# First attention by pairs of units, its first jobs in fp32, on eight cores

### Which function is being tuned?

```python
# layer 0: self-attention over x (16,128,256), channels first; ctx has the same shape
h = Wq[i] @ x[:, :, s:e] + Wi[i] @ ctx[:, :, s:e]      # i = 0, 1: each half of the positions has its weights
q, k, v = split(h)                                     # 16 heads of 64
prob = softmax((q + r_w_bias) . k / 8)
x = norm(Wo @ (prob . v) + bo + x)
# two layers of cross-attention to ctx, 16 heads of 128, with one more key and value (bias_k, bias_v)
for ly in (1, 2):
    x = x + cross_attention(layer_norm(x), ctx)
return x + gelu(layer_norm(x) @ w_fc1 + b_fc1) @ w_fc2 + b_fc2
```

### What was edited?

- The first attention goes by pairs: scores of both units, weighted sums of both units of the pair before, two projections, transposes of both units, further projections and the output product. Scores and transposes of a unit share two banks (`pair_bank`).
- GpSimd normalises both heads of each unit; VectorE only takes the reciprocals.
- The first four projections (`k0`, `q0` of two pairs) read the raw weights, x and u in fp32, with no split; four value projections move between and behind the first scores, and the two value pieces of the first half have their low part made by VectorE alone.
- The warm-up has 7 matmuls, and 5 more stand inside the first job.
- `scale_offset` makes the high half straight from the bank, ahead of the full one; at the end of the last layer the weighted sum of the last head comes one step earlier.
- The load of the context and of the first output biases is later.

```diff
+SPLIT_AHEAD = [("v0", 0, 0)]
+DVE_ALONE = [("v0", 0, 0), ("v0", 0, 1)]
+SPLIT_SELF = [([("v0", 0, 1)], [], [("qk", 2), ("wo0",)]), ([("qk", 3)], [], [("v0", 1, 0)]),
+              ([], [("qk", 4)], [("v0", 1, 1)]), ([], [("qk", 5)], [("qk", 6)]), ([], [], [("qk", 7)]), ([], [], [("kv", 0, 0)]),
+              ([], [("kv", 0, 1)], [("kv", 0, 2)]), ([], [("kv", 0, 3)], [])]
-WARM_UPS, WARM_NORM, WARM_TRANSPOSED = 9, 9, 5
+WARM_UPS, WARM_LOAD, WARM_NORM, WARM_TRANSPOSED = 7, 5, 9, 3
+AHEAD = [("k0", 0), ("q0", 0), ("k0", 1), ("q0", 1)]
+SELF_JOBS = [([("v0", 0, 0, 0), ("v0", 0, 0, 1)], [("v0", 0, 1, 0), ("v0", 0, 1, 1)], [("k0", 2)]),
+             ([], [("q0", 2), ("k0", 3)], [("v0", 1, 0, 0)]),
+             ([], [("q0", 3), ("v0", 1, 0, 1)], [("k0", 4)]),
+             ([], [("q0", 4), ("v0", 1, 1, 0)], [("k0", 5)]),
+             ([], [("q0", 5), ("k0", 6)], [("v0", 1, 1, 1)]),
+             ([], [("q0", 6), ("k0", 7)], []),
+             ([], [("q0", 7), FILL[0][0]], []),
+             ([], [FILL[0][1], FILL[0][2]], [])]
...
+        def pair_bank(s, x):
+
+            return (SB, TB)[s % 2][x]
...
 # GpSimd
-            for s in range(UNITS):
-                p, b = divmod(s, 2)
-                for piece in SPLIT_SELF.get(s, []):
+            for p, (early, middle, late) in enumerate(SPLIT_SELF):
+                for piece in early + middle:
                     split(piece)
-
-                pool.wait_ge(rec0_done, 2 * s + 2)
-
-                pool.wait_ge(normA_done, s + 1)
-                factor = rsum[1][:, b, :].rearrange("p (i o) -> p i o", o=1).to_broadcast([P, 2, L])
-                pool.tensor_tensor(probs[1][b][:], probs[1][b][:], factor, ALU.mult).then_inc(normB_done, 1)
...
+                for b in range(B):
+                    s = B * p + b
+
+                    for x, done in enumerate((normA_done, normB_done)):
+                        pool.wait_ge(rec0_done, 2 * s + x + 1)
+                        factor = rsum[x][:, b, :].rearrange("p (i o) -> p i o", o=1).to_broadcast([P, 2, L])
+                        pool.tensor_tensor(probs[x][b][:], probs[x][b][:], factor, ALU.mult).then_inc(done, 1)
+                for piece in late:
+                    split(piece)
...
 # ScalarE
+            for p in range(PAIRS):
+                (early, middle, late), (between, inner, outer) = SPLIT_SELF[p], SELF_JOBS[p]
+                for piece in early + middle:
+                    split(piece)
+                exps0(2 * p)
+                for job in between:
+                    evac(job)
+                exps0(2 * p + 1)
+                evac(inner[0])
+                if p:
+                    av_high(p - 1)
+                evac(inner[1])
+                pt_b(2 * p)
+                pt_b(2 * p + 1)
+                for piece in late:
+                    split(piece)
+                for job in outer:
+                    evac(job)
...
 # VectorE
+            for p in range(PAIRS):
+                (early, middle, late), (_, inner, outer) = SPLIT_SELF[p], SELF_JOBS[p]
+                maxima0(2 * p)
+                if p:
+                    maxima0(2 * p + 1)
+                for piece in early:
+                    split(piece)
+                norm0(2 * p)
+                if p == 0:
+                    maxima0(1)
+                for piece in middle:
+                    split(piece)
+                norm0(2 * p + 1)
+                evac(inner[0])
+                if p:
+                    av_low(p - 1)
+                pt_a(2 * p)
+                pt_a(2 * p + 1)
+                evac(inner[1])
+                for piece in late:
+                    split(piece)
+                for job in outer:
+                    evac(job)
...
 # TensorE
+            def project_direct(job):
+
+                n, piece = JOB[job], piece_of(job)
+                bank, w = bank_of(n), direct[DIRECT.index(piece)]
+                pe.wait_ge(direct_in[DIRECT.index(piece)], 16)
+                for src, moving in enumerate((X, u_raw)):
+                    if n == 0:
+                        pe.wait_ge((x_in, u_in)[src], 16)
+                    for c in range(2):
+                        cut = slice(256 * c + P * src, 256 * c + P * src + P)
+                        ins = pe.matmul(bank[:, 256 * c:256 * c + 256], w[:, cut], moving[:, :, P * c:P * c + P],
+                                        start=src == 0 and c == 0, stop=src == 1, skip_group_check=True)
+                    if n == 0 and src == 0:
+
+                        keep_warm(WARM_LOAD)
+                ins.then_inc(proj_done, 1)
...
-            for s in range(UNITS):
-                p, b = divmod(s, 2)
-                scores0(s)
-                for job in SELF_STEPS[s][:1]:
+            for p, (between, inner, outer) in enumerate(SELF_JOBS):
+                scores0(2 * p)
+                for job in between:
                     project(job)
-                if s:
-                    transposes0(s - 1)
-                if p >= 1:
-                    weighted0(s - 2)
-                for job in SELF_STEPS[s][1:]:
+                scores0(2 * p + 1)
+                if p:
+                    weighted0(2 * p - 2)
+                    weighted0(2 * p - 1)
+                if p == CONTEXT_PAIR + 1:
+                    pe.wait_ge(c_lo_ready, 1)
+                for job in inner:
                     project(job)
-                if b == 0 and p >= 2:
-                    out_product0(p - 2)
...
+                transposes0(2 * p)
+                transposes0(2 * p + 1)
+                for job in outer if p > 1 else []:
+                    project(job)
+                if p:
+                    out_product0(p - 1)
+                for job in outer if p <= 1 else []:
+                    project(job)
...
-                    head_values(ly, h)
+                    if ly < LAYERS - 1 or h < H + 2:
+                        head_values(ly, h)
+                    if ly == LAYERS - 1 and h == H + 1:
+                        head_values(ly, h + 1)
```

More of the change, by code:

```diff
@@ L66 @@
 STEPS = H + 4
-PIECES = SPLIT_AHEAD + in_steps(SPLIT_SELF, UNITS) + SPLIT_BRIDGE + in_steps(SPLIT_CROSS[0], STEPS) + SPLIT_BETWEEN
-PIECES += in_steps(SPLIT_CROSS[1], STEPS)
+RING = SPLIT_AHEAD + [piece for parts in SPLIT_SELF for part in parts for piece in part] + SPLIT_BRIDGE
+RING += in_steps(SPLIT_CROSS[0], STEPS) + SPLIT_BETWEEN + in_steps(SPLIT_CROSS[1], STEPS)
+PIECES = DIRECT + RING
 WHOLE = [piece for piece in PIECES if piece not in HALVES]
-NUMBER = {piece: i for i, piece in enumerate(PIECES)}
+NUMBER = {piece: i for i, piece in enumerate(RING)}
 HELD = ("wo0", "qo")
-SHORT = [x for x in PIECES if x[0] not in HELD]
-LONG = [x for x in PIECES if x[0] in HELD]
+SHORT = [x for x in RING if x[0] not in HELD]
+LONG = [x for x in RING if x[0] in HELD]
 CROSS_PIECES = in_steps(SPLIT_CROSS[0], STEPS) + in_steps(SPLIT_CROSS[1], STEPS)
 RAW_SLOTS, SHORT_SLOTS, LONG_SLOTS = 4, 5, 4
-WARM_UPS, WARM_NORM, WARM_TRANSPOSED = 9, 9, 5
+WARM_UPS, WARM_LOAD, WARM_NORM, WARM_TRANSPOSED = 7, 5, 9, 3
 HI_ACT = 1024
@@ L82, in lo_dve, with pooled @@
 def lo_dve(piece):
+    if piece in DVE_ALONE:
+        return PIECE
     return LO_DVE_CROSS if piece in CROSS_PIECES else LO_DVE
+def pooled(count):
+    return sum(piece not in DVE_ALONE for piece in RING[:count])
 def columns(piece, count=PIECE):
@@ L95 @@
 FILL = [[(kind, ly, j) for j in range(H // 2) for kind in "KV"] for ly in range(LAYERS)]
[L96 to L108, removed]
+AHEAD = [("k0", 0), ("q0", 0), ("k0", 1), ("q0", 1)]
+SELF_JOBS = [([("v0", 0, 0, 0), ("v0", 0, 0, 1)], [("v0", 0, 1, 0), ("v0", 0, 1, 1)], [("k0", 2)]),
[5 rows of a table added]
+             ([], [("q0", 7), FILL[0][0]], []),
+             ([], [FILL[0][1], FILL[0][2]], [])]
+SHIFT_PAIR = 2
 NEXT_SHIFT = [0, 5]
-CONTEXT_STEP = 11
+CONTEXT_PAIR = 5
 BRIDGE = FILL[0][3:13]
@@ L120, in cross_jobs @@
     return found + ([CROSS_FILL[ly][h]] if h in CROSS_FILL[ly] else [])
-JOBS = AHEAD + [job for step in SELF_STEPS for job in step] + BRIDGE
+JOBS = AHEAD + [job for parts in SELF_JOBS for part in parts for job in part] + BRIDGE
 JOBS += [job for h in range(STEPS) for job in cross_jobs(0, h)] + BETWEEN
@@ L211, in build @@
         k_sb, v_sb = sb("k_sb", [P, H, B, P + 1]), sb("v_sb", [P, B, 2048])
+        direct = [v_sb[:, 1, 512 * i:512 * i + 512] for i in range(len(DIRECT))]
         q_sb = [from_spare(B, P) for _ in range(2)]
@@ L232, in build @@
         shift_in = [sem(f"shift_in{i}") for i in range(2)]
+        direct_in = [sem(f"direct_in{i}") for i in range(len(DIRECT))]
         (x_in, u_in, small_in, ctx_in, out_bias_in, stored, const, split_hi_act, split_hi_dve, split_lo_dve, split_lo_pool,
@@ L302, in wait_split @@
             eng.wait_ge(split_lo_dve, NUMBER[piece] + 1)
-            if LO_DVE < PIECE:
-                eng.wait_ge(split_lo_pool, NUMBER[piece] + 1)
+            if piece not in DVE_ALONE:
```

(131 more changed lines are left out.)

23 lines of the change are left out of this document (8 added, 15 removed).

### What did one profiled run look like?

How to read it: one execution, slowest core, us unless ns; L and a number is a source line. 1 busy time by engine, 2 the same in 40 slices (tenths; PEclk the granted TensorE clock), 3 DMA queues, 4 the chain that set the end, 5 groups by cost and what they waited for, 6 DMA issues and landing times.

```text
span 254.0 us, 5708 instructions; the slowest of 8 cores (252.5 to 254.0 us)
## 1 busy us (share of the span) xinstructions
PE 244.1 (96%) x1966; PEld 220.6 (87%) x1966; DVE 175.7 (69%) x385; ACT 189.5 (75%) x493; POOL 107.7 (42%) x114
## 2 busy tenths in 40 slices
PE   6499999999999999999999999999999999999895
PEld 6488877887787878788999999999999999998895
DVE  1367886869576987558766776976965699965631
ACT  4369986879586897574887878986678899965480
POOL 2275464343143545324474344652268365730100
PEclk9689999999999999999999999999999999999999
DMA  5897344632202224071385334374253457900001
GB/s 142 253 237 239 108 141 131 93 100 83 85 1 85 83 83 143 26 252 55 122 240 165 135 123 144 101 208 129 99 190 110 141 166 210 80 5 0 3 1 41
DMA packets 10076, 30.18 MB, mean 119 GB/s; under 512 B 1120, under 2 KB 2880, under 8 KB 10048
## 3 DMA queue, kind: packets, MB, share of 16 engines
q1 hardware_dynamic: 9616, 28.25, 38.3%
q10 hardware_dynamic: 432, 1.57, 2.5%
HBM read 29.54 MB, written 0.28 MB: 117 GB/s over the span
## 4 chain that ended last, share of the span: by engine, by line
PE 84%; DVE 6%; ACT 4%; DMA 3%; issue 2%; SPq 0%; POOL 0%; ACTq 0%
PE bank L153 18%; PE bank L155 15%; PE bank L154 15%; PE bank L1010 6%; PE bank L980 6%; PE bank L995 5%; PE bank L1055 5%; PE bank L1136 5%; PE bank L1046 3%; DMA u_raw<-in_u 3%; ACT v_sb L648 1%; PE bank L1182 1%; DVE short_lo L710 1%; PE bank L1188 1%; PE bank L1183 1%
## 5 line engine op out<-in xcount | busy, mean ns | idle before, releaser
L424 POOL TENSOR_TENSOR short_lo<-raw,short_hi 128x576 fp32r<-128x576 f32 (+2 forms) x34 | 45.0, 1325 | 49.2 <-ACT short_hi L497 46.8
L497 ACT ACTIVATE short_hi<-raw 128x1024 fp32r<-128x1024 f32 (+1 forms) x34 | 34.4, 1011 | 0.9 <-DMA raw<-in_w_halves 0.9
L447 POOL TENSOR_TENSOR v_sb<-v_sb,c_rsum 128x256 f32<-128x256 f32 x32 | 19.6, 611 | 31.8 <-DVE c_rsum L793 31.8
L710 DVE TENSOR_TENSOR short_lo<-raw,short_hi 128x448 fp32r<-128x448 f32 (+2 forms) x34 | 30.0, 882 | 3.9 <-ACT short_hi L497 3.9
L460 POOL TENSOR_TENSOR pB<-pB,rsumB 128x512 f32<-128x512 f32 x16 | 17.0, 1060 | 34.8 <-DVE pA L829 34.8
L648 ACT ACTIVATE v_sb<-bank,c_nmax 128x129 f32<-128x129 f32 x64 | 23.1, 367 | 8.7 <-DVE c_nmax L886 8.2
L424 POOL TENSOR_TENSOR long_lo<-raw,long_hi 128x384 fp32r<-128x384 f32 (+1 forms) x17 | 20.4, 1202 | 8.3 <-ACT long_hi L497 8.1
L589 ACT ACTIVATE pA<-bank,nmaxA 128x256 f32<-128x256 f32 x32 | 14.9, 472 | 9.4 <-DVE nmaxA L816 9.1
L153 PE MATMUL bank<-q0h,long_hi 128*128 128x256 f32 x64 | 20.6, 322 | 0.4 <-DVE v_sb L735 0.4
L883 DVE COPY v_sb<-bank 128x256 f32<-128x256 f32 x32 | 13.6, 425 | 10.0 <-PE bank L1046 8.9
L1136 PE MATMUL bank<-k_sb,v_sb 128*128 128x129 f32 x128 | 19.9, 277 | 0.2
(11 more groups left out here) (162 smaller groups left out, 878.7 us busy)
## 6 DMA issues: line engine op xcount, KB each, us to landing
raw<-in_w SPq DMA_DIRECT2D x47, 512.0 KB, 4.0
raw<-in_w_halves SPq DMA_DIRECT2D x4, 256.0 KB, 5.8
v_sb<-shift_dram ACTq DMA_DIRECT2D x2, 512.0 KB, 5.5
u_raw<-in_out_biases SPq DMA_DIRECT2D x6, 128.0 KB, 9.0
shift<-shift_dram SPq DMA_DIRECT2D x1, 512.0 KB, 6.9
shift<-shift_dram ACTq DMA_DIRECT2D x1, 512.0 KB, 6.4
X<-in_x SPq DMA_DIRECT2D x1, 256.0 KB, 2.7
u_raw<-in_u SPq DMA_DIRECT2D x1, 256.0 KB, 6.6
```

The source lines that it names most:

```text
L424: pool.tensor_tensor(lo[:, cut], raw_of(piece)[:, cut], hi[:, cut].bitcast(F32), ALU.subtract).then_inc(split_lo_pool, 1)
L447: pool.tensor_tensor(cp[i][:, :, 0:P], cp[i][:, :, 0:P], factor, ALU.mult).then_inc(norm_done, 1)
L497: act.activation(hi[:, cut], raw_of(piece)[:, cut], ACT.Copy).then_inc(split_hi_act, 1)
L710: dve.tensor_tensor(lo[:, cut], raw_of(piece)[:, cut], hi[:, cut].bitcast(F32), ALU.subtract).then_inc(split_lo_dve, 1)
```

### What were the times without the change?

| what | value |
|---|---|
| median of 3 runs | 255.83 us (255.68 to 256.21) |
| the profiled execution's own time, its span | 255.84 us, 254.0 us |
| TensorE matmul busy | 244.1 us, 96% |
| VectorE, ScalarE, GpSimd busy | 175.7, 189.5, 107.7 us |
| chain that ended last, TensorE's share | 84% |
| TensorE busy from 30 to 50 us, 50 to 70, 70 to 90 | 20.00 us each |
| TensorE busy from 225 to 240 us, 240 to 254 | 13.98 us, 11.42 us |
| granted clock of TensorE from 0 to 8 us, 8 to 14, 14 to 18, 18 to 30 | 1.00, 0.50, 0.90, 1.00 |
| TensorE's longest wait up to 100 us | 3.3 us, for the low part of u |

### Did it help?

The edit cost 3.6% of the run time.

| | before | with the change |
|---|---|---|
| median | 255.75 us (255.45 to 256.21) | 265.10 us |
| runs compared | 255.45, 255.68, 255.83, 256.21 us | 264.69, 265.00, 265.19 us |
| ratio | | 1.0358 (95% interval 1.0343 to 1.0372) |
| start of the matmul of the means, that ends the first attention | 109.7 us | 118.2 us |
| from there to the end of the span | 144.3 us | 144.4 us |

The forecast was 251.0 us with a range of 248.5 to 254.0. In some runs a few cores are slower at a lower granted clock (here the fourth, 279.43 us, with cores 6 and 7 at 0.874 and the others at 0.969 to 0.987): such runs are left out of every ratio, and out of the medians where they would move them by more than 0.2 us. All of the loss lies ahead of 118.2 us: the rest takes as long as before, on all eight cores (144.2 to 144.5 us before, 144.3 to 144.6 after).

The account below looks back on a forecast made before the run. TensorE was taken to bound the first attention: 255.8 - 5.9 (tiling) - 0.5 (start) - 0.4 (end) + 2.0 (added waits) = 251.0 us. The range was 248.5 to 254.0 us.

Parts of the forecast that it names:

- TensorE bounds the kernel where the change acts: First attention: TensorE is busy in all 20.00 us of each 20 us stretch, so only its work and new waits count.
- short last pairs: Last pairs have no third projection; with ScalarE's splits before the exponentials, 0.3 us a pair, 2 us in all, was added.
- Fewer changes of tiling: First attention: 58 tiling changes on TensorE become 27; 31 at 0.19 us each save 5.9 us.
- The start: Start: fp32 jobs need only u, not its low part, so TensorE resumes 1.4 us earlier; 0.5 us kept as saving.
- GpSimd's four normalisations are mostly hidden: Each pair's transposes need four GpSimd normalisations, 1.06 us each, 4.2 us in a row, mostly hidden behind TensorE's work.
- The clock: At the start: if the clock stayed up there, 2 us more would be saved; not counted in the sum.
- The end: Ahead of the MLP: one conversion fewer, saving 0.4 us.
- The strongest way to the other side: GpSimd's splits stretch its normalisations; second unit's transposes wait 1 us or more in eight pairs: 257 us; no separate chance.

### Why was the prediction wrong?

The kernel became slower by 9.3 us, from 255.75 to 265.10 us, where 4.8 us less was forecast. The main cause of the outcome is where two weight splits stand in program order. In the first two pairs, the split of the piece that the last projection of the pair reads comes behind the copies of the transposes on ScalarE and VectorE, and behind the normalisations on GpSimd; TensorE's next job is the one that reads it, so it waits 3.6 and 2.9 us, and around the end of each wait its granted clock fell to 0.50 for some 3 us. With nothing but these two splits placed ahead of the normalisations, the kernel took 257.47 us, 7.6 us less than with the change.

- **"TensorE bounds the kernel where the change acts."** True of the kernel before, whose TensorE is busy all the time from 18 to 109.7 us. It was carried over to the changed kernel without following each projection back to its split. This is the step that failed: all new waits together were put at 2 us, as splits "before the exponentials" and short last pairs at 0.3 us a pair (2.4 us for eight pairs), and the sum had no term for a split that stands behind the transposes and ahead of the job that needs it. In its place the runs showed 6.5 us of waits and an estimated 3.2 us of half clock. The chain that sets them is the copy of a transpose (0.6 us), ScalarE's split (1.05) and GpSimd's low part (1.8).
- **Fewer changes of tiling, 31 at 0.19 us, 5.9 us.** This held where it can be read. In a pair with equal jobs and no wait, four changes less gave 0.72 us, 0.18 us each, both in the changed kernel (9.75 to 9.03 us) and in the kernel in which most new waits were taken out (11.14 to 10.42 us). The rows of the kernel before show where the time of one change goes: about 0.1 us more ahead of the first matmul of the new tiling and 0.1 us more behind it (starts 0.31 and 0.22 us apart, where 0.22 and 0.12 are usual).
- **The start, 0.5 us.** Mis-sized on the good side. The 0.5 us were the author's estimate of what is left of the 1.4, and no run shows them; what the runs showed in their place is about 1.3 us. On the slowest core the first scores began at 16.25 us and not at 18.85, in spite of the dearer fp32 products (14 matmuls of 256 columns from 10.04 to 16.25 us, 0.44 us each, where three fp32r passes take 3 x 0.12: in the kernel before they start at 15.06, 15.17 and 15.29 us). Two value projections (2.8 us) had moved behind that point and one q0 projection (1.5 us) ahead of it, which leaves about 1.3 us of the 2.6. The granted clock from 8 to 14 us was 1.00, where it had been 0.50 before, and TensorE's longest idle time ahead of it was 1.5 us, not 3.3. So the clock did stay up, but the 2 us more that the forecast had named for that case did not come on this core. It waited for its first weight piece, and the five warm-up matmuls inside the first job then ran until 10.04 us, though u had landed by 6.99 us. On the other seven cores of the changed kernel the first matmul on u began at 6.87 to 7.87 us and the first scores at 13.22 to 14.62 us (17.35 to 18.31 before).
- **GpSimd's four normalisations are mostly hidden.** Too good. In the kernel with the splits mended, the transposes waited 4.1 us for GpSimd, and giving head A back to VectorE brought another 3.0 us (257.47 to 254.51 us). The sum of 4.2 us for four normalisations was right (1.04 us each, 1.42 for one beside a low part of VectorE). What was mis-sized is how late they begin, put at about 2 us behind the first scores: in pairs 2 to 5 of the changed kernel it was 3.7 to 3.8 us, in pair 7 4.2 and in pair 6 6.0 us, since VectorE does the maxima of both units (four of 0.6 us) ahead of the first reciprocal. In pair 6 the low part of the context stands ahead of these too. From that pair:

```profile
90.24 1.91 DVE L871 TENSOR_TENSOR c_lo<-c_raw,c_hi 128x512 fp32r<-128x512 f32 x1
92.08 0.68 DVE L836 TENSOR_REDUCE nmaxA<-bank 128x2 f32<-128x512 f32 x1
...
94.47 0.15 DVE L844 RECIPROCAL rsumA<-sumsA 128x2 f32<-128x2 f32 x1
94.70 1.04 POOL L479 TENSOR_TENSOR pA<-pA,rsumA 128x512 f32<-128x512 f32 x1 [1.26 <-DVE rsumA L844]
...
98.17 0.66 PE L1042 MATMUL bank<-small,pA 128*128 128x128 f32 x4 [0.34 <-POOL pA L479]
99.17 0.66 PE L1042 MATMUL bank<-small,pB 128*128 128x128 f32 x4 [0.34 <-POOL pB L479]
```

The four groups of transposes wait 0.46, 0.72, 0.34 and 0.34 us, one behind each normalisation. They cost more than that: with a wait of 0.34 us the groups start 1.00 us apart, without one 0.44 (24.84 and 25.28 us), so 0.56 us are lost. Moving the low part of the context behind the maxima, and GpSimd's splits of the last two pairs behind its normalisations, gave 1.3 us (254.51 to 253.19 us). The order of maxima and reciprocals wasn't tried by itself.
- **The clock.** The forecast took it into account at the start alone. With TensorE kept busy through the two waits by warm-up matmuls, the projections still had to wait for the splits, and the kernel took 262.15 us (261.99 to 264.51), in the profiled run with full clock on all cores: about 2 to 3 us of the loss is the clock.
- **The end, 0.4 us.** Not there. From the matmul of the means to the end of the span it is 144.3 us before and 144.4 after. The first matmul of the MLP does come sooner behind the standard deviation (239.67 - 236.96 = 2.71 us before, 247.99 - 245.61 = 2.38 after), but from there to the end it takes 14.3 us before and 14.6 after. What eats the 0.3 us stays open.
- **The strongest way to the other side** was splits on GpSimd that come ahead of its normalisations and make the transposes wait 1 us or more in each of eight pairs, 257 us. Such waits were there with the two late splits mended (4.1 us), but over 1 us only in pairs 1 and 6, and GpSimd's own splits were not what held them up: in the changed kernel, in pairs 1 to 6, GpSimd sat idle for 0.5 to 2.2 us ahead of its first normalisation, until a reciprocal of VectorE came. That the kernel with these waits left took 257.47 us is partly luck. The larger mechanism, a split behind the transposes, was not seen.

The sum, run by run: 265.10 us with the change; 257.47 with two splits earlier; 254.51 with head A back on VectorE too; 253.19 with the last pairs mended too; 255.7 before. With head A alone given back the median was 263.23 us, since the late splits still set the end of both pairs. The best kernel is 2.6 us below the kernel before, although fewer changes of tiling (5.6 us) and the start (1.3 us) promise 6.9. It still has 1.5 us of waits of transposes for GpSimd, which cost more than they show, and 1.2 us of others between its first scores and the matmul of the means, where the kernel before had none; the division of the rest stays open.

### What carries over to other kernels?

When a reordering packs an engine's work into longer runs, follow every operand of every run back through the program order of the other engines: a step that cost nothing while the work was spread becomes a wait if it stands behind something that the packed run itself produces. Here the idle TensorE paid twice, since its granted clock fell to 0.50 too: the waits of 3.6 and 2.9 us cost an estimated 1.7 and 1.5 us more, worked out from the clock of the stretches behind them. And a large wait can hide what a second one costs: what head A's normalisation on GpSimd costs could not be told from the noise until the late splits were gone, and was 3.0 us after that.

### What did the runs show of the hardware?

Behind the first wait the clock fell only after TensorE had resumed: it waited until 29.53 us, worked at first at full clock (starts 0.12 us apart, from 30.68 us on 0.21), and the granted clock read 0.67 from 30 to 32 us and 0.50 from 32 to 34 us while it was busy throughout; from 34 us on it was all but full again (0.98). Behind the second wait it was down when TensorE resumed at 44.65 us: 0.91 from 43.0 to 44.6 us, in which TensorE did nothing, and 0.50 from 44.6 to 47.6.

```profile
30.00:32.00 2.00, 2.00 (x15) 0.67 0.63 195
32.00:34.00 2.00, 2.00 (x24) 0.50 0.81 262
34.00:36.00 2.00, 2.00 (x20) 0.98 0.17 68
```

VectorE and GpSimd stretched each other: VectorE's low part of 128x448 took 0.62 us when it began just ahead of GpSimd's (27.55 and 27.59 us), and 1.42 us when it began beside GpSimd's running low part; GpSimd's product of a head took 1.04 us alone and 1.42 when it began beside VectorE's running low part (52.24 us, VectorE's from 51.38 to 52.76). VectorE's low part that began at 28.49 us ends at 29.91, 0.5 us behind the end of GpSimd's at 29.43. Why they do so is not shown by any run.

```profile
28.49 1.42 DVE L734 TENSOR_TENSOR long_lo<-raw,long_hi 128x448 fp32r<-128x448 f32 x1 [0.32 <-ACT long_hi L518]
```
